# Expert stage of a transformer layer: half items at a denser pace in eight buffers, the search split over eight steps, a down ring of fourteen

## The diff under test

Items are held in eight buffers in place of five, and the half items are spread over 19 steps of the loop in place of 26. Pair sum 1 is made right after item 1, no longer inside item 2. The search for the chosen pairs beyond the kept rows, and item 2, stood ahead of the loop on VectorE; item 2 is now made in step 0, and the search in eight portions in steps 2 to 9. The down ring has fourteen slots in place of sixteen, with the first fourteen chunks negated in the attention stage. The scratch space for dynamic DMA is set to 8192 bytes.

```diff
--- before.py
+++ after.py
@@ -192,7 +192,7 @@
 
 
 
-    SLOTS, IN_FLIGHT, AHEAD = 16, 4, 3
+    SLOTS, IN_FLIGHT, AHEAD = 14, 4, 3
 
     def __init__(self, core, source, sb):
         self.source = source
@@ -796,7 +796,7 @@
         for h in range(HEADS):
             if h + 1 < HEADS:
                 value_high(h + 1)
-            if h % 2:
+            if h % 2 and HEADS // 2 + h // 2 < down.SLOTS:
                 down.negative(act, HEADS // 2 + h // 2)
             if h < 2:
                 value(h + 4)
@@ -981,9 +981,10 @@
     SILUS = LEAD + 1
     RG = 4
     ITEMS = ROWS // RG * TT
-    VS, WS = 5, 3
+    VS, WS = 8, 3
     ITEMS_AHEAD = 3
-    ITEM_STEPS = 26
+    ITEM_STEPS = 19
+    SEARCH = 2
     UP_AHEAD = 4
     SPLIT_EARLY = 2
     O, H, G = 0, 4, 6
@@ -1305,6 +1306,7 @@
             if i // TT == ROWS // self.RG - 1:
                 last = v[:, 0, self.RG - 1, NK - 1:NK]
                 dve.wait_ge(self.paired, i + 1)
+                dve.wait_ge(self.ext, 1)
                 dve.tensor_tensor(last, last, self.EXT[:, i % TT:i % TT + 1], ALU.add).then_inc(self.extended, 1)
 
         def choose_outer(i):
@@ -1317,7 +1319,7 @@
                 dve.tensor_tensor(self.V[:, i % self.VS, n:KH], wide(self.S2[:, e][:, :, None, :], s),
                                   wide(self.S1[:, e, rg * self.RG:(rg + 1) * self.RG][:, :, :, None], s), ALU.add).then_inc(self.dve_sums, 1)
             keep_chosen(i, 0)
-            if i:
+            if i and i != TT:
                 add_pairs(i - 1)
             keep_chosen(i, 1)
 
@@ -1335,6 +1337,7 @@
         thresholds(range(self.CLS, LISTS), 2)
         choose_outer(1)
         choose_inner(1)
+        add_pairs(1)
 
         chain = Chain(dve, self.class_chain)
         step, need = chain.step, chain.need
@@ -1360,27 +1363,32 @@
         dve.scalar_tensor_tensor(self.VC[:, NK - 1:NK], self.EXT[:, TT:TT + 1], core.FOLD[:, ROWS - 1:ROWS], self.VC[:, NK - 1:NK],
                                  ALU.mult, ALU.add).then_inc(self.class_v, 1)
 
-        f = "p n a b -> p n (a b)"
-        dve.tensor_tensor(self.CHOSEN[:, 0:c].rearrange(f), self.CAND[:, 0:c].rearrange(f),
-                          wide(self.TAU[:, 0:c][:, :, None], [P, c, TOPK * TOPK]), ALU.is_ge).then_inc(self.marked, 1)
-        for n in range(c):
-            last = dve.max_index(out=self.IDX[:, n], in_max=self.TOP[:, n, 0], in_values=self.S1[:, n])
-        last.then_inc(self.firsts, 1)
-        dve.wait_ge(self.firsts, 1)
-        dve.tensor_scalar(self.BEYOND[:, 0:c], self.IDX[:, 0:c], float(ROWS), None, ALU.is_ge).then_inc(self.firsts, 1)
-        dve.wait_ge(self.marked, 1)
-        dve.tensor_tensor(self.CHOSEN[:, 0:c], self.CHOSEN[:, 0:c], self.CAND[:, 0:c], ALU.mult).then_inc(self.marked, 1)
-        dve.wait_ge(self.firsts, 2)
-        dve.wait_ge(self.marked, 2)
-        dve.tensor_tensor(self.CHOSEN[:, 0:c], self.CHOSEN[:, 0:c], wide(self.BEYOND[:, 0:c][:, :, :, None], [P, c, TOPK, TOPK]),
-                          ALU.mult).then_inc(self.picked, 1)
-        for i in range(2, self.ITEMS_AHEAD):
-            choose_outer(i)
-            choose_inner(i)
-        dve.wait_ge(self.picked, 1)
-        for y in range(TT):
-            last = dve.reduce_sum(self.EXT[:, y:y + 1], self.CHOSEN[:, y * KH:(y + 1) * KH].rearrange("p n a b -> p (n a b)"), AX.X)
-        last.then_inc(self.ext, 1)
+        def search(step):
+
+            c, f = self.CLS, "p n a b -> p n (a b)"
+            if 0 <= step < 4:
+                for n in range(c * step // 4, c * (step + 1) // 4):
+                    last = dve.max_index(out=self.IDX[:, n], in_max=self.TOP[:, n, 0], in_values=self.S1[:, n])
+                last.then_inc(self.firsts, 1)
+            if step == 4:
+                dve.wait_ge(self.firsts, 4)
+                dve.tensor_scalar(self.BEYOND[:, 0:c], self.IDX[:, 0:c], float(ROWS), None, ALU.is_ge).then_inc(self.firsts, 1)
+                dve.tensor_tensor(self.CHOSEN[:, 0:c].rearrange(f), self.CAND[:, 0:c].rearrange(f),
+                                  wide(self.TAU[:, 0:c][:, :, None], [P, c, TOPK * TOPK]), ALU.is_ge).then_inc(self.marked, 1)
+            if step == 5:
+                dve.wait_ge(self.marked, 1)
+                dve.tensor_tensor(self.CHOSEN[:, 0:c], self.CHOSEN[:, 0:c], self.CAND[:, 0:c], ALU.mult).then_inc(self.marked, 1)
+            if step == 6:
+                dve.wait_ge(self.firsts, 5)
+                dve.wait_ge(self.marked, 2)
+                dve.tensor_tensor(self.CHOSEN[:, 0:c], self.CHOSEN[:, 0:c], wide(self.BEYOND[:, 0:c][:, :, :, None], [P, c, TOPK, TOPK]),
+                                  ALU.mult).then_inc(self.picked, 1)
+            if step == 7:
+                dve.wait_ge(self.picked, 1)
+                for y in range(TT):
+                    last = dve.reduce_sum(self.EXT[:, y:y + 1], self.CHOSEN[:, y * KH:(y + 1) * KH].rearrange("p n a b -> p (n a b)"), AX.X)
+                last.then_inc(self.ext, 1)
+
         def weigh(c):
             w = c % self.WS
             if self.WS <= c < self.SPLIT_UP + self.WS:
@@ -1402,6 +1410,11 @@
                 dve.wait_ge(self.w_high, c - self.SPLIT_UP + 1)
                 dve.tensor_tensor(self.WL[:, c % 2], self.WF[:, c % self.WS], self.WH[:, c % 2].bitcast(F32),
                                   ALU.subtract).then_inc(self.w_low, 1)
+            if c == 0:
+                for i in range(2, self.ITEMS_AHEAD):
+                    choose_outer(i)
+                    choose_inner(i)
+            search(c - self.SEARCH)
             for n in self.halves(c):
                 choose_inner(n // 2) if n % 2 else choose_outer(n // 2)
             if c % 2 and LATE <= self.next_late(c - 1) < UNITS:
@@ -1419,7 +1432,7 @@
 
 
 def build_program():
-    nc = bass.Bass("TRN2", target_bir_lowering=False)
+    nc = bass.Bass("TRN2", target_bir_lowering=False, dynamic_dma_scratch_size=8192)
     dram = lambda n, s, kind="ExternalInput": nc.dram_tensor(n, list(s), F32, kind=kind).ap()
     consts = dram("consts", [P, CONST_W])
     mix = dram("mix", [P, MIX_W])
```

## What the kernel has to compute

```python
h = tok(x)                                    # (8, 256, 512) from the complex recurrence
h = concat([cls_tok, h], axis=1)              # (8, 257, 512)
h = h + attention(layernorm(h), w_qkv, w_o)   # 16 heads of 128
h = h + ffn(layernorm(h), Wq, keys, e_down, e_up)

def ffn(x, Wq, keys, e_down, e_up):           # H=4 heads, K=8, DK=64, 4096 experts, NK=128
    q = (x @ Wq).reshape(b, t, H, 2, DK)
    sim1 = einsum('bthd,hkd->bthk', q[..., 0, :], keys[:, :, 0, :])
    sim2 = einsum('bthd,hkd->bthk', q[..., 1, :], keys[:, :, 1, :])
    s1, i1 = top_k(sim1, K)
    s2, i2 = top_k(sim2, K)
    all_scores = (s1[..., :, None] + s2[..., None, :]).reshape(b, t, H, K * K)
    all_indices = (i1[..., :, None] * NK + i2[..., None, :]).reshape(b, t, H, K * K)
    final_scores, pk_idx = top_k(all_scores, K)
    final_indices = take_along_axis(all_indices, pk_idx, -1)
    hidden = silu(einsum('btd,bthkd->bthk', x, e_down[final_indices]))
    hidden = hidden * relu(final_scores)
    return einsum('bthk,bthkd->btd', hidden, e_up[final_indices])
```

## Baseline

| | before |
|---|---|
| time, median of 3 | 371.76 us (370.4 to 372.74) |
| time of the profiled execution | 372.34 us |
| span of its slowest core, and of all | 370.7 us (362.4 to 370.7) |
| PE busy | 299.2 us (81%) |
| DVE busy | 261.2 us (70%) |
| ACT busy | 235.4 us (64%) |
| POOL busy | 50.8 us (14%) |
| DMA | 44.66 MB, mean 120 GB/s |

### Profiler output for the unedited kernel

One profiled execution on the slowest core, in us unless ns is written; L12 is line 12 of the kernel. 1 busy time (PEld: TensorE's weight loads), 2 busy tenths in 40 slices (PEclk: granted clock), 3 DMA queues, 4 the chain that ended last, 5 costly groups with the idle time before them and its releaser, 6 DMA issues.

```text
span 370.7 us, 7790 instructions; the slowest of 8 cores (362.4 to 370.7 us)
## 1 busy us (share of the span) xinstructions
PE 299.2 (81%) x2464; PEld 269.2 (73%) x2464; DVE 261.2 (70%) x561; ACT 235.4 (64%) x599; POOL 50.8 (14%) x79
## 2 busy tenths in 40 slices
PE   0122405696999999999789998999799999999976
PEld 0111305585788888887789987999799999998866
DVE  4999899575566665561455565778997777769963
ACT  0899995364566665563455644399877887769500
POOL 0000000420111111000211202010334432000000
PEclk9999999989699999999969999999899999999989
DMA  7200000058747375661488885022469988613301
GB/s 192 75 1 0 0 0 4 4 127 239 182 125 228 104 225 168 170 174 56 114 198 229 236 191 116 2 59 57 83 118 228 233 199 197 140 57 116 113 0 60
DMA packets 17865, 44.66 MB, mean 120 GB/s; under 512 B 1952, under 2 KB 3104, under 8 KB 17824
## 3 DMA queue, kind: packets, MB, share of 16 engines
q0 software_dynamic: 9216, 16.78, 23.3%
q1 hardware_dynamic: 8608, 27.37, 22.6%
HBM read 43.62 MB, written 0.53 MB: 119 GB/s over the span
## 4 chain that ended last, share of the span: by engine, by line
PE 61%; ACT 17%; DVE 9%; issue 9%; DMA 2%; DVEq 0%; ACTq 0%; SPq 0%
PE psum L94 38%; PE psum L1129 9%; PE psum L907 4%; ACT m_z L497 4%; ACT m_angle L487 3%; PE psum L1148 3%; ACT e_v L1209 3%; ACT w_high L173 2%; PE psum L539 2%; PE psum L576 2%; DMA w_raw<-weights 1%; DVE t_v_scaled L830 1%; PE psum L886 1%; DVE e_v L1304 1%; PE psum L1093 1%
## 5 line engine op out<-in xcount | busy, mean ns | idle before, releaser
L1209 ACT ACTIVATE e_v<-e_second,e_first 128x128 f32<-128x128 f32 x224 | 68.6, 394 | 0.0
L1299 DVE SCALAR_TENSOR_TENSOR e_v<-e_v,e_tau 128x512 f32<-128x512 f32 x64 | 46.9, 749 | 14.2 <-ACT e_v L1209 13.8
L1129 PE MATMUL psum<-e_w,w_raw 128*128 128x258 f32 x224 | 54.9, 389 | 0.0
L220 POOL DMA_DIRECT2D d_low<-down_rows x32 | 28.0, 876 | 177.7 <-ACT d_low L214 177.7
L94 PE MATMUL psum<-x_high,w_high 128*128 128x258 f32 x176 | 52.3, 297 | 0.0
L94 PE MATMUL psum<-x_low,w_high 128*128 128x258 f32 x176 | 50.5, 287 | 0.0
L94 PE MATMUL psum<-x_high,w_low 128*128 128x258 f32 x176 | 50.3, 286 | 0.0
L178 DVE TENSOR_TENSOR w_low<-w_raw,w_high 128x1024 fp32r<-128x1024 f32 x34 | 41.5, 1225 | 11.9 <-ACT w_high L173 11.9
L1129 PEld LDWEIGHTS psum<-e_w,w_raw 128*128 128x128 f32 x224 | 41.2, 194 | 5.0
L173 ACT CAST w_high<-w_raw 128x1024 fp32r<-128x1024 f32 x34 | 35.4, 1046 | 8.0 <-DMA w_raw<-weights 7.0
L94 PE MATMUL psum<-x_high,d_high 128*128 128x258 f32 x128 | 40.3, 315 | 0.0
(11 more groups left out here) (230 smaller groups left out, 700.3 us busy)
## 6 DMA issues: line engine op xcount, KB each, us to landing
w_raw<-weights SPq DMA_DIRECT2D x50, 512.0 KB, 5.1
d_high<-down_rows POOLq DMA_DIRECT2D x32, 256.0 KB, 5.3
d_low<-down_rows POOLq DMA_DIRECT2D x32, 256.0 KB, 4.8
out<-tokens SPq DMA_DIRECT2D x4, 129.0 KB, 1.8
m_inputs<-mix SPq DMA_DIRECT2D x1, 259.0 KB, 2.8
e_keys<-keys SPq DMA_DIRECT2D x2, 128.0 KB, 4.3
constants<-consts SPq DMA_DIRECT2D x1, 96.5 KB, 2.6
```

What stands on the lines that cost most here:

```text
L220: pool.dma_start(self.L[:, c % self.SLOTS], self.source[c], accum_op=ALU.add).then_inc(self.lows[c % self.IN_FLIGHT], 16)
L1129: last = pe.matmul(o, stream.raw(u, part, f), self.WF[:, c % self.WS], start=start, stop=stop)
L1209: made = act.activation(self.V[:, i % self.VS, h, r], self.S2[:, y * KH + h], ACT.Identity, bias=self.S1[:, y * KH + h, rg * self.RG + r:r ...
L1299: dve.scalar_tensor_tensor(a, a, self.TAU[:, y * KH + h:y * KH + h + 1], a, ALU.is_ge, ALU.mult).then_inc(self.kept, 1)
```

## A guess before measuring

TensorE was taken to bound the expert phase. Gains of 2 us at the start and 3.9 at the end, against stalls of 3.5 and 1, gave -1.4, taken as about -2: 370.0 us, range 366.3 to 375.0.

## On the chip

Run time went up by 2.5%.

The changed kernel takes 381.47 us (median of 4 runs, 380.45 to 381.99) against 372.25 us before (4 runs, 370.4 to 372.74). The ratio is 1.025, 95% interval 1.021 to 1.030: slower by 9.2 us.

A forecast was written before the change was run, and what follows sets the result against it.

The forecast's parts named there:

- the size of the stalls: Expert loop: five steps with two half items, ScalarE's negated row landing late, stall TensorE 0.7 us each, some 3.5 us.
- an overlap of waits: Whole sum: the terms give -1.4 us, but with the waits partly overlapping it was put at about -2 us.
- The start: First turn: with the search gone from before it, TensorE's wait for the pair sum of item 1 shrinks about 2 us.
- The end: After the last down product: 3.9 us lost to late items can be won; about 1 us of stall remains in step 20.
- The pace of a free step: Expert loop on TensorE: a step with a down product takes 3.62 us, 1.44 of it the down product.
- the price of an addition on ScalarE: Half-item sums in the expert loop: one addition costs 0.29 us, so about 9.2 additions a step take 2.7 us.
- the search: VectorE in the loop: loaded by search and denser items, it ends the last item about 340; about 1 us stall in step 20.
- The other side that it named: Tight steps: accumulating transfers land at 6.6 us, 5 x 2 us more stalls, partly absorbed, 377 us; slower by over 1%: 0.20.

## Review

### Why the prediction was wrong

It forecast 370.0 us (366.3 to 375.0), a small gain; measured were 381.5 us, a loss of 9.2.

**The main cause.** The rows of the down table are negated by ScalarE and completed by an accumulating transfer. With a ring of fourteen slots in place of sixteen the row negated in a step is needed two steps later, before it was four; and with the half items (the sums of scores that become gates) over 19 steps in place of 26 ScalarE has up to sixteen additions (4.7 us) ahead of the negation in its step. Down product, silu, sums, negation, transfer and the down product three chunks on form a loop; in a step with two half items it takes 13.25 us where TensorE's three steps take 10.9. TensorE waits 7.8 to 10.5 us for these transfers, and the 17 steps take 73.3 us in place of 62.4. With the negation alone moved ahead of the sums the kernel takes 372.1 us, the same as before (ratio 0.9997, 0.9969 to 1.0025). With sixteen slots again and seven item buffers it takes 374.0 us and waits for no transfer at all, against 387.9 us with seven buffers and fourteen slots.

**The step that failed: the size of the stalls.** The prediction saw this loop, counted five steps with two half items, and gave 0.7 us to each stall, 3.5 us in all. The stage lost 10.9 us. The stalls came where it put them, for chunks 18, 21, 24, 26 and 29. In the mean of the eight cores each is 1.4 us, and with the smaller waits for neighbouring chunks TensorE waits 7.6 us in the 17 steps. Four things were too small:

- The difference itself. It set 5.3 us of ScalarE and 5.1 us from negation to landing against the 9.4 us that TensorE gives, which makes 1.0 us and not 0.7.
- Pieces that it left out. On each turn 0.24 us pass between the landing and the first matmul. The transfers of chunks 18 and 26 were issued 0.98 and 1.17 us after the negation, where 0.54 is usual (likely because of the smaller scratch space, which no run changed alone).
- The spread of the transfers. The transfers of the five chunks took 4.8 us in the mean (3.8 to 7.0), little more than the 4.6 that it used; but those of chunks 21 and 29 took 6.1 and 5.4 in the mean. In the turn of the loop from 283.56 to 296.81 us the transfer took 5.69, and the way from the end of one down product to the start of the next that depends on it was 11.5 us, where two steps and a part give 9.4: the wait of 2.1 us. The slowest core had four stalls of 1.7 to 2.1 us and one of 0.4.
- The cost of a stall beyond its wait. The five waits inside the 17 steps of the slowest core sum to 7.9 us, but those steps took 73.6 in place of 17 x 3.62 = 61.5, 12.1 more. Of the other 4.2 us about 1.2 are some 0.24 us at each wait even at full clock, and about 2.9 are matmuls that ran at the lower clock after the waits of 2.6 and 2.1 us. The windows view of that core after shows the granted clock (PEclk) before it, at it and after it; each line has the window, its length, the busy time of PE, PEld, DVE, ACT and POOL, then the clock, the DMA share and GB/s:

```profile
262.00:266.00 4.00, 1.40 (x13) 1.19 (x12) 3.64 (x7) 4.00 (x14) 1.25 (x2) 1.00 0.90 173
266.00:270.00 4.00, 4.00 (x19) 3.60 (x18) 4.00 (x8) 2.90 (x10) 1.43 (x2) 0.57 0.68 150
...
296.00:300.00 4.00, 3.19 (x16) 3.22 (x17) 2.88 (x4) 0.46 (x3) 1.43 (x2) 0.64 1.15 248
...
346.00:352.00 6.00, 4.73 (x18) 4.01 (x19) 2.02 (x10) 0.00 (x0) 0.00 (x0) 0.72 0.00 0
```

The first stretch holds a wait of 2.6 us, and in the second TensorE is granted 0.57 of 2.4 GHz in the mean, so it spent most of it at the lower level of 1.2 GHz; the same at 296 after a wait of 2.1 and at 346 after one of 1.9. In the chain of waits twelve matmuls took 2.64 us at 296.81, in place of 1.71 after the wait at 283.56. The prediction had no term for this. It also put its sum of -1.4 us at -2, for an overlap of waits that it took from no row.

ScalarE was not overloaded: on the slowest core it stood idle for 2.2 to 3.5 us before the silu of each down product of the 17 steps that had stalled for over 1 us. What counts is the order of its work.

**The start: 2 us forecast, 0.1 gained.** The step was that the search no longer stands before the first turn (a turn is TensorE's transpose of the gates of one chunk). It does not, and the first turn's wait of 2.2 us is gone. But TensorE comes then to down product 14, whose chunk is no longer negated in the attention stage but after the sums of the first three items. Its transfer landed at 265.05 us, and TensorE waited 2.6 us for it. With sixteen slots, where chunk 14 is ready early, the same piece took 2.3 us in place of 4.7, so the ring took the forecast 2 us. They would not all have stayed: with sixteen slots TensorE then waited 1.4 and 0.3 us at turns 3 and 4 for VectorE, which now makes item 2 between the gated weights of the first steps, and the 17 steps took 63.9 us in place of 62.4. The prediction applied the ring's cost to the loop only and left it out here.

**The end: 2.9 forecast (3.9 won and 1 given back), 0.7 to 0.9 gained.** ScalarE's long run of sums at the end of the loop has gone, as forecast, and with it the waits of 0.4 and 2.0 us at turns 24 and 28. A wait of 1.8 to 1.9 us has come at turn 21, in the step where the prediction put 1 us: VectorE makes the last items there, and the gated weights of chunk 19 stand behind them in its queue. On the slowest core matmuls at the lower clock follow it (eight take 2.89 us in place of 1.74); the kernel before had the like behind its own wait (3.28 us). Its 3.9 us were read from a core with such a spell, which is 1.7 us (36.1 against 34.4 us on the cores without one) and not ScalarE's work. The medians of the last stage differ by 1.7 us, about half of it because only two cores in place of four had the spell.

**What held.** The pace of a free step (3.62 us), the price of an addition on ScalarE (0.29 us) and the search: spread over steps 2 to 9 it stopped TensorE nowhere in the changed kernel. The price of the addition agrees with the Trainium skill, VectorE: DVE Perf Modes, the section on the TRN2 errata, which has 350 cycles measured for a ScalarE copy of 128 elements from SBUF; an estimate from that at ScalarE's 1.2 GHz is 0.29 us, and the trace has 14.13 us for 48.

**The other side that it named.** The prediction gave 377 us for transfers at their slow end, 6.6 us, in the tight steps. This is not what came: the transfers of the five chunks took 4.8 us in the mean, and 4.9 for the same chunks in the kernel before. The loss has the place that this rival names, more waiting in the tight steps, but is made of the four parts above.

For the transfer, the Trainium skill, DMA: Bandwidth & Descriptors, section Anatomy of one DMA, fits a transfer issued from GpSimd as 2.0 us plus its bytes at 436 GB/s; an estimate from that for 256 KB is 2.6 us. No accumulating transfer on the slowest core was as short: 3.9 us at the least, 5.0 in the median, beside the other streams (DMA share 0.68 to 1.15 in the first three windows above). The measurement decides.

**The gain that did not come.** Even with the loop broken the kernel only equals the one before (372.1 against 373.0 us). TensorE still waits for chunk 14 (1.9 to 2.1 us), for other transfers (0 to 2.0 us) and at turn 21 (2.0 us), where the kernel before waited 2.2 us for the first pair sums and 2.0 us at turn 28. Whether eight buffers with sixteen slots would bring a gain was not tried, since they do not fit in memory together; that stays open. So does a ring of fourteen with two more chunks negated ahead of the loop, for which their slots are free.

### What to carry to other kernels

Before taking slots from a ring, follow its loop: which instruction refills it, what stands ahead of that in its engine's queue, and how many steps lie between the refill and the use. Work made denser on that engine and a shorter ring each cost under 0.4% here and together 2.5 to 4%. Put the refill (here 0.6 us of ScalarE) ahead of the bulk work in the step. Count every piece of such a loop, the issue and the start after the landing too, take the difference to the time at hand as it comes out, and add for each wait what it costs beyond itself: here the 17 steps lost 11.3 us in the mean of the cores for 7.6 us of waits. Read the time lost at the end of a stage on several cores, as one of them may have a spell at the lower clock that the others do not have.

### What was not expected of the hardware

After waits of 1.9 to 2.6 us the granted clock of TensorE was 0.57 to 0.72 over the next stretch of 4 to 6 us, and 1.00 before them; after the waits of 1.9 and 1.75 us at 283 and 318 us it stayed at full speed (down products of 1.71 and 1.70 us), and on core 3 after one of 3.1 us too (granted clock 1.00 from 294.4 to 298 us). The same length of wait thus sometimes costs 1 to 2 us more and sometimes not: before, the end stage took 34.4 us on half of the cores and 36.1 on the others with the same wait of 2.0 us in both.

With the scratch space for dynamic DMA at 8192 bytes two of the issues by GpSimd, eight chunks apart, came 0.4 and 0.6 us late on all eight cores of all four kernels; with the space as it was, none of these did. That the space is the cause was not tested alone.
